# Last down chunks tile by tile with norm and transposes beside them, and another order for the experts' splits, choice and first products

## The diff under test

Down projection: the first six chunks run as before, the last five (`LATE`) tile by tile. As a tile is complete, VectorE adds it and takes its statistics, GpSimd forms its power, VectorE normalises it and TensorE transposes it through banks 6 and 7, each with semaphores of its own. The first query product stands before the last tile's down products, and the transposes of the last two tiles stand inside the start of attention.

Experts: the high and low splits of the first experts come after the last attention unit's exponentials on ScalarE and after its multiplications on GpSimd. The input's first three tiles are normalised and transposed before the last projection, and the first expert's hidden product is made for these three tiles, then the last tile's transposes and the router, then the product of the last tile. The choice of two experts is made by two passes of maximum and comparison over arrays of 64 elements for each partition instead of a comparison of all pairs of 1024. The order of the experts is changed: one half of the shared expert first, the other half last. The transposes of the gates stand behind the output of the third expert, and the bias matmuls ahead of the last expert's output.

```diff
...
@@ -73,6 +74,13 @@
         self.n = base + (hi - lo) * per
+def expert_at(e):
+    if not isinstance(e, int):
+        return e + 1
+    return 0 if e == 0 else 1 if e == EX - 1 else e + 1
...
@@ -347,7 +359,7 @@
                     sp.wait_ge(in_me, 16 * e)
-                sp.dma_start(me_raw[:, e], moe_w[e]).then_inc(in_me, 16)
+                sp.dma_start(me_raw[:, e], moe_w[expert_at(e)]).then_inc(in_me, 16)
@@ -382,9 +394,12 @@
                 sp_wait(m_lo_out, e - ER + 1)
-                sp.dma_start(one(me_raw, e % ER), moe_w[bass.ds(e, 1)].squeeze(0)).then_inc(in_me, 16)
-            plain_loop(sp, ER, EX, expert_weights)
+                w = expert_at(e)
+                src = moe_w[w] if isinstance(w, int) else moe_w[bass.ds(w, 1)].squeeze(0)
+                sp.dma_start(one(me_raw, e % ER), src).then_inc(in_me, 16)
+            plain_loop(sp, ER, EX - 1, expert_weights)
+            expert_weights(EX - 1)
             for t in range(NT):
@@ -539,7 +554,13 @@
                     attention_split(0, part, half)
-            rstd(2)
+            def hidden_rstd(t):
+                g.wait_ge(h_var, t + 1)
+                g.tensor_tensor(rs[:, t:t + 1], ve[:, t:t + 1], nh[:, t:t + 1], ALU.pow).then_inc(h_rs, 1)
+            for t in range(NT - 1):
+                hidden_rstd(t)
@@ -557,6 +578,7 @@
             q_pow(0)
+            hidden_rstd(NT - 1)
             attention_step(0, 0, False)
@@ -575,14 +597,13 @@
-            attention_step(HK - 1, 1, False)
-            attention_step(HK - 1, 2, False)
+            for s in range(1, 4):
+                attention_step(HK - 1, s, False)
             low_in(0, 0)
-            attention_step(HK - 1, 3, False)
+            rstd(2, 0, NT - 1)
             low_out(0, 0)
-            rstd(3, 0, NT - 1)
             low_in(1, 1)
-            rstd(4, NT - 1, NT)
+            rstd(3, NT - 1, NT)
@@ -758,8 +779,9 @@
-            hidden_high(1, SX)
+            def tile_high(t):
+                a.wait_ge(h_ps, t + 1)
+                copy(xt[0][:, :, t * P:(t + 1) * P], quarters(bank(6 + t % 2)), SX).then_inc(h_hi, 1)
@@ -791,6 +813,8 @@
                                  accum_out=den[:, h:h + 1]).then_inc(a_e, 1)
+                if isinstance(j, int) and u == 0:
+                    tile_high(NT - 1)
                 if more:
@@ -798,7 +822,10 @@
+            tile_high(0)
+            tile_high(1)
             q_square(0)
+            tile_high(2)
             q_high(0)
@@ -825,30 +852,21 @@
-            def exponentials(u):
-                for h in range(R):
-                    a.wait_ge(a_sm, 4 * u + h + 1)
-                    a.activation(sc[:, h], sc[:, h], ACT.Exp, bias=mneg[:, h:h + 1], scale=-1.0,
-                                 accum_out=den[:, h:h + 1]).then_inc(a_e, 1)
             last = HK * NT - 1
-            scale(0)
-            attention_step(HK - 1, 1, False)
-            scale(1)
-            q_square(last)
-            exponentials(last - 1)
-            q_high(last)
-            a.wait_ge(a_q, HK * NT)
-            high_in(0, 0)
+            for s in range(1, 3):
+                attention_step(HK - 1, s, False)
             for h in range(R):
-                p_high(last - 1, h)
-            o_high(last - 2)
-            high_out(0, 0)
-            exponentials(last)
+                a.wait_ge(a_sm, 4 * last + h + 1)
+                a.activation(sc[:, h], sc[:, h], ACT.Exp, bias=mneg[:, h:h + 1], scale=-1.0,
+                             accum_out=den[:, h:h + 1]).then_inc(a_e, 1)
             for h in range(R):
...
                 p_high(last, h)
+            scale(0)
+            high_in(0, 0)
+            high_out(0, 0)
+            scale(1)
             high_in(1, 1)
...
@@ -878,10 +896,11 @@
-            expert_step(0, 0)
-            expert_step(0, 1)
+            for e in range(3):
+                expert_step(e // 2, e % 2)
             gates_out()
-            with a.Fori(1, EX // 2 - 1) as j:
+            expert_step(1, 1)
+            with a.Fori(2, EX // 2 - 1) as j:
                 for s in range(2):
@@ -1053,20 +1072,37 @@
-            def down(i, first=False, last=False):
+            def down(i, t, first=False, last=False):
+                lhs = [cols(one(h, i), t * P, P) for h in og]
+                return product(bank(t), lhs, [one(h, i) for h in wf], first, last)
+            def down_chunk(i, first=False):
                 pe.wait_ge(o_lo, i + 1)
                 for t in range(NT):
-                    lhs = [cols(one(h, i), t * P, P) for h in og]
-                    mm = product(bank(t), lhs, [one(h, i) for h in wf], first, last)
-                    if last:
-                        mm.then_inc(d_ps, 1)
+                    down(i, t, first)
+            def down_tile(t):
+                for i in range(FT - LATE, FT):
+                    pe.wait_ge(o_lo, i + 1)
+                    mm = down(i, t, last=i == FT - 1)
+                mm.then_inc(d_ps, 1)
+            def tile_transposes(t):
+                pe.wait_ge(h_nm, t + 1)
+                if t >= 2:
+                    pe.wait_ge(h_lo, t - 1)
+                for k in range(KD):
+                    mm = pe.transpose(bank(6 + t % 2)[:, k * P:(k + 1) * P], xn[:, t, k * P:(k + 1) * P], ident[:, :])
+                mm.then_inc(h_ps, 1)
             pe.wait_ge(w_lo, NCH)
-            down(0, first=True)
-            plain_loop(pe, 1, FT - 1, down)
-            down(FT - 1, last=True)
-            hidden_transposes(1)
+            down_chunk(0, first=True)
+            plain_loop(pe, 1, FT - LATE, down_chunk)
+            down_tile(0)
+            down_tile(1)
+            tile_transposes(0)
+            down_tile(2)
+            tile_transposes(1)
@@ -1076,6 +1112,8 @@
                 t = s % 4
+                if isinstance(j, int) and u < NT:
+                    pe.wait_ge(h_lo, u + 1)
                 for k in range(KD):
@@ -1095,6 +1133,8 @@
                         pe.wait_ge(a_sm, 4 * u - 3 + h)
+                    else:
+                        pe.wait_ge(h_out, h + 1)
                     rhs = [cols(one(w, grp), b * SKV, SKV) for w in kt]
@@ -1104,6 +1144,8 @@
                     pe.wait_ge(a_ol, u)
+                else:
+                    pe.wait_ge(h_lo, NT)
                 for k in range(KD):
@@ -1128,6 +1170,8 @@
                 scores(j, s)
+                if isinstance(j, int) and u == 0:
+                    tile_transposes(NT - 1)
                 if not isinstance(j, int) or u >= 2:
@@ -1135,8 +1179,9 @@
-            pe.wait_ge(xt_lo, 2 * KD)
             q_unit(0, 0)
+            down_tile(3)
+            tile_transposes(2)
             q_transposes(0)
@@ -1151,12 +1196,48 @@
+            def hidden(e, q, pieces=((0, TOK),)):
+                pe.wait_ge(m_lo_in, e + 1)
+                if not isinstance(e, int) or e >= 2:
+                    pe.wait_ge(m_v, e - 1)
+                for lo, hi in pieces:
+                    for i in range(2):
+                        if not isinstance(e, int) and i == 1:
+                            pe.wait_ge(g_c, 1)
+                        for k in range(KD):
+                            lhs = [w[:, q, i * D + k * P:i * D + (k + 1) * P] for w in me]
+                            mm = product(bank(2 * q + i)[:, lo:hi], lhs, [h[:, k, lo:hi] for h in xt], k == 0, k == KD - 1)
+                        if hi == TOK:
+                            mm.then_inc(m_h, 1)
+            def experts_out(e, q):
+                biases = isinstance(e, int) and e == EX - 1
+                if biases:
+                    for t in range(NT):
+                        pe.wait_ge(m_x, (e - 1) * NT + t + 1)
+                        pe.matmul(bank(4 + t), gt[0:NE + 1, 0, t * P:(t + 1) * P], b3[0:NE + 1, 0], start=True,
+                                  stop=False)
+                pe.wait_ge(m_hl, e + 1)
+                pe.wait_ge(m_lo_out, e + 1)
+                for t in range(NT):
+                    if biases:
+                        pass
+                    elif not isinstance(e, int) or e >= 1:
+                        pe.wait_ge(m_x, (e - 1) * NT + t + 1)
+                    elif t == NT - 1:
+                        pe.wait_ge(r_sub, 1)
+                    product(bank(4 + t), [h[:, q, t * P:(t + 1) * P] for h in ht],
+                            [w[:, q, 2 * D:3 * D] for w in me], not biases, True).then_inc(m_y, 1)
             project(HK - 1, 2)
             values(HK - 1, 3)
+            for t in range(NT - 1):
+                expert_transposes(t)
             project(HK - 1, 3)
-            for t in range(NT):
-                expert_transposes(t)
+            pe.wait_ge(xe_lo, NT - 1)
+            hidden(0, 0, ((0, TOK - P),))
+            expert_transposes(NT - 1)
             pe.wait_ge(xe_lo, NT)
@@ -1166,47 +1247,17 @@
             mm.then_inc(r_ps, 1)
-            def hidden(e, q):
-                pe.wait_ge(m_lo_in, e + 1)
-                if not isinstance(e, int) or e >= 2:
```

(131 more changed lines are left out.)

## The computation

```python
# end of the FFN: o is quantised, wd are the down weights
x = x + einsum('bsi,hi->bsh', o, wd)
# attention, on h = layernorm(x)
q = rmsnorm(heads(h @ q_proj_w.T)); k = rmsnorm(heads(ctx @ k_proj_w.T)); v = heads(ctx @ v_proj_w.T)
attn = softmax(q @ k.T * scale + mask)
x = x + (attn @ v) @ o_proj_w.T
# experts, on xt = layernorm(x)
scores = softmax(xt @ router_w + router_b) + router_bias
g = scores.reshape(T, GROUPS, E // GROUPS)
_, gidx = top_k(g.max(axis=-1), LIM)            # 2 of 4 groups stay
masked = where(keep[:, :, None], g, -inf).reshape(T, E)
_, idx = top_k(masked, K)                       # 2 of 16 experts
gate = zeros((T, E)).at[arange(T)[:, None], idx].add(take_along_axis(scores, idx, 1))
for e in experts:
    h = silu(xt @ w1[e] + b1[e]) * (xt @ w2[e] + b2[e])
    y += gate[:, e, None] * (h @ w3[e] + b3[e])
z = silu(xt @ sw1 + sb1) * (xt @ sw2 + sb2) @ sw3 + sb3
x = x + y + z
```

## Where the time went without the edit

| what | value |
|---|---|
| median of 3 runs | 880.07 us (878.45 to 882.62) |
| profiled execution, its own time | 883.29 us |
| its span | 881.5 us |
| mean granted TensorE clock | 0.931 |
| TensorE busy | 740.5 us (84%) |
| VectorE busy | 675.4 us (77%) |
| ScalarE busy | 495.5 us (56%) |
| GpSimd busy | 498.9 us (57%) |
| chain that ended last | TensorE 63%, VectorE 19%, issue 5% |

### Profiler output for the unedited kernel

How to read it: one execution, slowest core, us unless ns; L and a number is a source line. 1 busy time by engine, 2 the same in 40 slices (tenths; PEclk the granted TensorE clock), 3 DMA queues, 4 the chain that set the end, 5 groups by cost and what they waited for, 6 DMA issues and landing times.

```text
span 881.5 us, 14614 instructions
## 1 busy us (share of the span) xinstructions
PE 740.5 (84%) x3483; PEld 349.1 (40%) x3483; DVE 675.4 (77%) x1395; ACT 495.5 (56%) x900; POOL 498.9 (57%) x473
## 2 busy tenths in 40 slices
PE   0379879788780685799999999999999778999997
PEld 0134444343340233344444444444444233344443
DVE  6877768698999723788888888888888847466666
ACT  3333546566973301777777777777777524455551
POOL 2853636654767000678888888888884413244431
PEclk9869979799996696899999999999999978999999
DMA  7210013121102012467766666666645411223321
GB/s 312 72 60 0 1 48 119 48 72 48 49 1 95 0 39 91 79 165 176 184 146 147 145 149 146 146 146 148 144 95 96 96 37 36 95 87 105 107 71 48
DMA packets 147601, 84.84 MB, mean 96 GB/s; under 512 B 137185, under 2 KB 137441, under 8 KB 144626
## 3 DMA queue, kind: packets, MB, share of 16 engines
q1 hardware_dynamic: 147570, 84.47, 37.1%
HBM read 49.85 MB, written 1.05 MB: 58 GB/s over the span
## 4 chain that ended last, share of the span: by engine, by line
PE 63%; DVE 19%; issue 5%; ACT 4%; POOL 3%; DMA 2%; DVEq 1%; SPq 1%; ACTq 1%; POOLq 0%
PE ps L895 20%; PE ps L896 19%; PE ps L897 19%; DVE arena L1228 4%; ACT arena L598 3%; DVE arena L1225 3%; DVE arena L1222 2%; POOL arena L556 1%; PE ps L1089 1%; DVE dsc L1225 1%; DVE mm L1463 1%; DMA arena<-arena 1%; DVE arena L1491 1%; PE ps L962 1%; DVE arena L1560 1%
## 5 line engine op out<-in xcount | busy, mean ns | idle before, releaser
L895 PE MATMUL ps<-arena 128*128 128x512 f16 (+1 forms) x988 | 385.1, 390 | 30.7 <-DVE arena L1228 11.8
L896 PE MATMUL ps<-arena 128*128 128x512 f16 (+1 forms) x988 | 383.9, 389 | 0.0
L897 PE MATMUL ps<-arena 128*128 128x512 f16 (+1 forms) x988 | 383.2, 388 | 0.0
L598 ACT ACTIVATE arena<-arena 128x512 f32 (+7 forms) x372 | 248.1, 692 | 143.3 <-DVE arena L1228 33.3
L895 PEld LDWEIGHTS ps<-arena 128*128 128x128 f16 (+1 forms) x988 | 98.5, 100 | 151.7 <-issue 26.2
L1228 DVE SCALAR_TENSOR_TENSOR arena<-ps,arena 128x512 f32<-128x512 f32 (+2 forms) x182 | 123.2, 703 | 39.5 <-ACT arena L598 32.2
L897 PEld LDWEIGHTS ps<-arena 128*128 128x128 f16 (+1 forms) x988 | 98.8, 100 | 123.3 <-issue 11.8
L896 PEld LDWEIGHTS ps<-arena 128*128 128x128 f16 (+1 forms) x988 | 98.7, 100 | 111.0 <-issue 9.0
L556 POOL TENSOR_SCALAR arena<-arena,rden 128x512 f32<-128x512 f32 x128 | 114.0, 890 | 25.6 <-DVE rden L1580 16.5
L1222 DVE TENSOR_TENSOR arena<-arena 128x512 f16<-128x512 f32 (+3 forms) x143 | 115.1, 841 | 5.8 <-ACT arena L598 5.4
L598 ACT ACTIVATE arena<-ps 128x512 f16<-128x512 f32 (+4 forms) x114 | 64.2, 588 | 72.0 <-PE ps L936 36.8
(11 more groups left out here) (122 smaller groups left out, 732.8 us busy)
## 6 DMA issues: line engine op xcount, KB each, us to landing
arena<-in_moe_w SPq DMA_DIRECT2D x18, 768.0 KB, 4.4
arena<-in_ffn_w SPq DMA_DIRECT2D x33, 256.0 KB, 2.7
arena<-in_wq SPq DMA_DIRECT2D x8, 1024.0 KB, 5.0
arena<-in_wo SPq DMA_DIRECT2D x8, 1024.0 KB, 5.2
arena<-in_kv_w SPq DMA_DIRECT2D x4, 1024.0 KB, 5.0
arena<-in_ctx SPq DMA_DIRECT2D x1, 2048.0 KB, 9.4
arena<-in_ctx_t SPq DMA_DIRECT2D x1, 2048.0 KB, 13.8
arena<-arena SPq DMA_TRANSPOSE x128, 3.3
```

The costliest lines, as they stand in the source:

```text
L598: return a.activation(out_, in_, ACT.Copy, scale=scale, bias=bias)
L895: pe.matmul(out_, lhs[0], rhs[0], start=first, stop=False)
L896: pe.matmul(out_, lhs[0], rhs[1], start=False, stop=False)
L897: return pe.matmul(out_, lhs[1], rhs[0], start=False, stop=last)
```

## Timing with the edit

Faster: a run takes 3.1% less time than it did.

The changed kernel takes 853.52 us (median of 4 runs, 852.69 to 856.5) against 881.35 us for the kernel before in the same comparison. The ratio is 0.9693 (95% interval 0.9654 to 0.9732): 3.1% faster, 27.8 us by the medians.

What follows compares the result with a forecast made beforehand. TensorE waits at two seams and is nearly always busy in attention and the expert loop, so savings there reach the end: 880 - 18 - 14 - 4 + 3, near 848 us with 1 us for instruction order; range 840 to 859.

Steps and rivals of the forecast that it cites:

- the first seam: Between down projection and attention: small steps run beside 60 down matmuls, saving about 19 us, 18 after one more VectorE step.
- the second: Seam from last projection to bias matmuls: 36.6 us, of which about 22 us are needed, saving about 14 us.
- 10.5 us of work and waits: Behind the down work: about 7.5 us of query products, transposes and a score product, plus 3 us of waits.
- query products at full clock: Before attention: two query products of 12 matmuls each, counted within the about 7.5 us TensorE still owes.
- about 22 us of work and waits that stay: Between attention and experts: 60 expert matmuls 13 us, router 1.9, transposes about 1.5, last-tile wait about 1.5, VectorE 3.
- The waits themselves: Between attention and experts: about 1.5 us for the last tile, 3 us for VectorE's splits and gates.
- The delay of the first expert's product by later splits: Strongest way to the other side: GpSimd's and ScalarE's later splits delay it 15 us; with VectorE's crowded attention start, 885 us.
- bias terms: Four bias pairs of 1.05 us leave the expert stretch (4 us); about 3 us come back before the last products.
- The end was to give back 3 us: Kernel's end: bias pairs return before the last products, where VectorE's seven adds end the kernel; about 3 us given back.
- no product would wait for the new choice: Expert seam: VectorE's ranks of 7.65 and 1.22 us become some twelve operations of 0.2 us, with no product waiting.

## Afterwards

### Why the prediction was right, and where its sum was off

The forecast was 848 us, between 840 and 859, and faster; 853.52 us was measured. The gain is 27.8 us where 32 were forecast. The main cause is as it was argued: at two seams TensorE waited for chains of small steps on the other engines and then went on at half clock. The change took 17.2 us out of the first seam and 9.5 us out of the second, as the traces have it, and as TensorE was busy nearly throughout in attention and in the expert loop, this reached the end. With the down part alone the kernel took 862.38 us against 880.8 (18.4 us faster), with the experts' part alone 871.76 us (9.0 us faster).

- The seam between down projection and attention was put at 18 us. The size is right: 17.2 us in the traces from the first down product to the first value product, 18.4 us with this part alone. It was read as a chain of small steps run beside 60 down matmuls. Two readings in it are off and nearly cancel. The 324.4 us taken for the end of the last down product are the end of the first token tile's; TensorE's last one ends at 326.3 us, so 27.8 us and not 29.8 lay ahead of the first score step. And 10.5 us of work and waits were left standing after the change, where 9.0 us stand: 3.7 us between the down products and 5.3 us behind them. With 12 matmuls as cover (one late chunk instead of five) the kernel took 863.14 us, 9.6 us slower than the changed one, and the stretch has 64.8 us instead of 55.1. So the cover is worth more than half of this seam; the other 7.5 us, from 72.3 before, come with tile-by-tile work and one late chunk alone. The sum priced the query products at full clock without saying why they should have it: before, the transposes and the first query product ran at a granted clock of 0.50 to 0.59; after, the stretch has 1.00; with 12 matmuls as cover it has 0.58. The cover also keeps the clock.

- The seam between attention and experts was put at 14 us. This is the term that was mis-sized: it measured 9.5 us. It was got as the 36.6 us from the last projection to the bias matmuls, less about 22 us of work and waits that stay, and the work was counted as 60 wide expert matmuls. The stretch holds 87: behind the wait for the gates stand the third expert's hidden product (24 matmuls) and three matmuls of the second expert's output. These 27 are 5.8 us at 0.22 us, and they stay after the change. Up to the end of the same 87th matmul the stretch had 36.4 us before and has 26.5 us after, and 0.4 us of transposes of the gates now come later: 9.5 us. They are 4.1 us of TensorE's waits (4.2 us instead of 8.3), some 3.9 us of work at half clock, and 1.5 us of transposes that moved ahead of the last projection. The waits themselves were sized right: 1.49 us for the last tile where 1.5 were allowed, and 2.75 us for the first expert's low half where 3 were allowed. The delay of the first expert's product by later splits, which the forecast named as its main danger, did not come: the product starts at 692.8 us, right behind the last projection.

- Within that second wait is something that the forecast did not have. GpSimd's subtractions of 2.13 and 1.16 us held up VectorE's operations (2.08 us instead of 0.23 us and 1.54 instead of 0.69). With those subtractions held back the two fell to 0.23 and 0.69 us, but the next pair was stretched to 2.45 us, and TensorE waited 1.79 us for the second expert's output instead. The kernel took 851.39 us, which the intervals don't separate from 853.52, and its trace has 0.8 us less from the last tile's transposes to the last hidden product. So this is real, but not what the seam's sum was short of. The Trainium skill, "SBUF — State Buffer", section "Who interferes with whom", states that a VectorE instruction with two inputs in SBUF contends with a GpSimd instruction that reads SBUF, and calls the ports that they share an exclusive lock. This trace agrees: the stretched operation begins at 707.33 us and ends at 709.41, and GpSimd's subtraction runs from 707.19 to 709.32.

- With its bias terms, 4 us gained and 3 given back, the experts' part was put at 15 us; alone it measured 9.0 us. Besides the 87 matmuls the clock has a part in this: in the execution with the experts' part alone TensorE came out of the wait for the low half at a granted clock of 0.50, where the changed kernel's trace has 1.00, and from the last unit's first value product to the last hidden product it has 2.7 us more.

- The end was to give back 3 us and gave back 4.2 us: 14.7 us behind the last hidden product instead of 10.5. The bias matmuls take 3.70 us there, and the last outputs begin behind all of them and then run at a clock of 0.54. Of the 4.2 us that these matmuls took in the middle, nothing is left as a gain. Moving them to the middle in the new order made the kernel slower (859.81 us), so the place is no fault either.

- That no product would wait for the new choice was right in the changed trace. But the choice itself carried little: with the old comparison of all pairs the kernel took 855.31 us (ratio 0.9697, against 0.9693), and TensorE waited 0.84 us for a low half that VectorE writes behind the choice. The 4.1 us that TensorE had stood for the gates before are covered mostly by the order, since two experts' products now lie ahead of the gates.

- A gain that the forecast did not have came in attention itself: from the first to the last unit's first value product 337.4 us became 334.9. This belongs to the experts' part. With the down part alone the stretch has 337.5 us, with the experts' part alone 335.0, and the four other kernels that have both parts lie between 334.1 and 335.1. Near its end TensorE waited 2.83 us for a low half that VectorE writes (2.84 us with the down part alone); wherever the experts' splits stand behind the last exponentials, the wait at this place is 0.19 or 0.20 us.

### What to carry to other kernels

Where two stages of TensorE work meet in a chain of small VectorE, ScalarE and GpSimd steps, finish the first stage tile by tile and leave each tile enough products to cover the next one's chain; count the cover twice, once for the idle time and once for the products that would follow at half clock. When a stretch of a trace is to be shortened, count the products that stand between its two ends in the kernel's own order: here 27 were left out of 87, and that was the largest error of the sum. At a seam look also at what GpSimd does beside VectorE's small steps, since one long elementwise operation there made a step of 0.2 us two longer, though it cost little time in the end. Work moved to the very end of this kernel was paid in full: it gave back all that it had cost before.

### What the runs showed of the hardware

A wait of TensorE had no fixed price, and the longer one was not the dearer. Five traces have the wait for the first expert's low half ahead of the same 12 matmuls. It was followed by a granted clock of 1.00 in the changed kernel (wait 2.75 us), of 0.62 with one late chunk (2.22 us), of 0.73 with the old choice (3.87 us), and of 0.50 to 0.52 with the experts' part alone and with the biases in the middle (3.88 us each). The same 12 matmuls took 0 to some 2.5 us more for it. The low half came at the same time in all five, 14.3 us behind the start of the last tile's transposes; the two waits under 3 us are shorter because TensorE ran part of its work ahead of them at half clock (the granted clock was 0.52 from 700.5 to 703.0 us in the changed kernel and 0.68 from 710.5 to 713.0 us with one late chunk, where the three others had 1.00). So half clock ahead of this wait cost nothing, and behind it cost its full length. The instructions from the last unit on are the same in the changed kernel and in the one with one late chunk, so that only the first kept its full clock behind the wait is not the edit's doing; what decided it, these traces don't show. The Trainium skill, "TensorE: Matmul & The Clock Gate", section "What's actually happening", tells of two levels of the clock and of transitions whose place varies from run to run. These five traces agree with it: each matmul starts 0.22 or 0.43 us behind the one before it but for one or two at a change, and the shares between 0.50 and 1.00 are means over stretches with such a change in them.

The eight float32 bias matmuls, 17 rows by 512 columns, took 3.70 us together in the chain at the end, as much as 17 of the kernel's 128-row float16 matmuls at full clock (0.22 us each), and 1.05 us for each pair in the middle, where float16 matmuls stand between the pairs.
